# Reordered transfers, fold and transposes in a feed-forward, attention, feed-forward kernel on one core

### Which function is being tuned?

```
def _L0_attn_ref(x, W_qkv, b_qkv, W_out, b_out):
    qkv = x @ W_qkv + b_qkv
    q, k, v = jnp.split(qkv, 3, axis=2)
    ...                                     # to (B, N, 16 heads, 16)
    energy = jnp.einsum('bqhe,bkhe->bqhk', q, k)
    attn = jax.nn.softmax(energy, axis=-1) / sqrt(E)
    out = jnp.einsum('bihv,bvhd->bihd', attn, v)
    return out.reshape(B, N, E) @ W_out + b_out
...
x = x + 0.5 * _L0_ffn_ref(_layernorm(x), ...)
x = x + _L0_attn_ref(_layernorm(x), ...)
x = x + 0.5 * _L0_ffn_ref(_layernorm(x), ...)
```

### What does the change do?

In the first block the sixteen small bias transfers go from the weight loads to behind the rows of the first four pairs, with a semaphore of their own; the scaled bias of queries and keys is made later. The fold of the biases goes from the middle of the slot update to the end of the block, and its operands get buffers of their own. The statistics of attention's first batch are taken after 20 tiles of the add-back instead of 24, and its two transposes are issued by ScalarE's queue instead of SyncE's. In attention's opening all projections of the third group come before the first maxima, and the load of the second batch comes after the layout of three groups. In attention's inner order the store of the inverse and its spread are two calls, and in the middle of a batch the maxima's rows are issued between them.

```diff
             raw_qk = raw[:, 0:2 * KT * D].rearrange("p (k n) -> p k n", k=KT)
-            raw_v, raw_o = [raw[:, (2 + i) * KT * D:(3 + i) * KT * D].rearrange("p (k n) -> p k n", k=KT) for i in range(2)]
-            b_v_wide = raw[:, 4 * KT * D:4 * KT * D + KT * P].rearrange("p (k n) -> p k n", k=KT)
+            raw_v = raw[:, 2 * KT * D:3 * KT * D].rearrange("p (k n) -> p k n", k=KT)
+            if attn_weights is not None:
+                raw_o, b_v_wide = sb("raw_o", [P, KT, D], F32, own)[:, :, :], sb("b_v_wide", [P, KT, P], F32, own)
...
                     sp.dma_start(raw_qk, w_qkv[:, 0:2 * D].rearrange("(k p) n -> p k n", p=P)).then_inc(c.raw_loaded, 16)
+
+                def load_bias():
+                    b_qkv = attn_weights[1]
                     for i in range(2):
                         for g in range(GROUPS):
                             src = b_qkv[i * D + g * 64:i * D + (g + 1) * 64].rearrange("(j e d o) -> e d j o", j=2, e=2, o=1)
                             for e in range(2):
-                                sp.dma_start(c.b_raw[64 * i + 32 * e:64 * i + 32 * e + 32, g:g + 1], src[e]).then_inc(c.raw_loaded, 16)
+                                sp.dma_start(c.b_raw[64 * i + 32 * e:64 * i + 32 * e + 32, g:g + 1], src[e]).then_inc(c.b_raw_loaded, 16)
...
                     if attn_weights is not None and p == RP - 1:
+                        load_bias()
                         sp.wait_ge(c.weight_low, 18)
-                        sp.wait_ge(c.fold_ready, 1)
                     load(p)
...
                 if attn_weights is not None:
-                    sp.wait_ge(y_ready[1], QP)
-                    for part, made in ((0, c.xn_high), (1, c.xn_low)):
-                        sp.wait_ge(made, 1)
-                        sp.dma_start_transpose(c.xn_parts[:, part].rearrange("p t k n -> p (t k) n"),
-                                               c.x_parts[:, part].rearrange("p t d -> p (t d)")).then_inc(c.xn_turned, 16)
-                    sp.wait_ge(c.xn_turned, 32)
+                    sp.wait_ge(c.b_raw_loaded, 16 * 4 * GROUPS)
...
                 gate_inputs(0, range(MT))
                 gate_inputs(1, (0, 1))
-                if attn_weights is not None:
-                    fold_bias()
                 queries_keys(0)
                 values(0)
                 scores(0)
                 slots_again(0)
-                if attn_weights is not None:
-                    pe.wait_ge(c.b_o_ready, 1)
                 gate_inputs(1, range(2, MT))
...
                 back(*range(10, PAIRS * TILES))
+                if attn_weights is not None:
+                    fold_bias()
...
                 update(0, 1)
-                if attn_weights is not None:
-                    take_fold()
                 candidate(1, 0)
...
-                    add_back(*range(12, 24))
+                    add_back(*range(12, 20))
                     first_statistics()
-                    add_back(*range(24, PAIRS * TILES))
+                    add_back(*range(20, PAIRS * TILES))
+                    take_fold()
...
-                    pool.wait_ge(c.raw_loaded, 16 * (5 + 4 * GROUPS))
+                    pool.wait_ge(c.raw_loaded, 16 * 5)
...
-                    pool.tensor_scalar(c.b_qk[:, :], c.b_raw[:, :], QK_SCALE, None, ALU.mult).then_inc(c.raw_scaled, 1)
-                    pool.wait_ge(c.raw_scaled, 4)
+                    pool.wait_ge(c.raw_scaled, 3)
...
                 slot_rstd(1)
                 if attn_weights is not None:
+                    pool.wait_ge(c.b_raw_loaded, 16 * 4 * GROUPS)
+                    pool.tensor_scalar(c.b_qk[:, :], c.b_raw[:, :], QK_SCALE, None, ALU.mult).then_inc(c.raw_scaled, 1)
                     first_rstd()
                     first_low()
...
+                def first_turn():
+                    for part, made in ((0, c.xn_high), (1, c.xn_low)):
+                        act.wait_ge(made, 1)
+                        act.dma_start_transpose(c.xn_parts[:, part].rearrange("p t k n -> p (t k) n"),
+                                                c.x_parts[:, part].rearrange("p t d -> p (t d)")).then_inc(c.xn_turned, 16)
+                    act.wait_ge(c.xn_turned, 32)
+
                 if attn_weights is not None:
                     first_load()
                     first_normalise()
+                    first_turn()
...
-    opening = [("qk", i) for i in range(8)] + [("v", i) for i in range(TT)] + [("max", v) for v in range(3)]
-    for i in range(4):
-        opening += [("qk", 8 + i), ("max", 3 + i)]
-    opening += [("max", v) for v in range(7, SW)] + [("turn_max", 0)] + [("max", v) for v in range(SW, AHEAD)]
+    opening = [("qk", i) for i in range(8)] + [("v", i) for i in range(TT)] + [("qk", 8 + i) for i in range(4)]
+    opening += [("max", v) for v in range(SW)] + [("turn_max", 0)] + [("max", v) for v in range(SW, AHEAD)]
...
-            def spread(b, b0, n):
+            def keep_inverse(n):
+                sp.wait_ge(inv_ready, n + 1)
+                sp.dma_start(inv_rows[n % KT].rearrange("h (r t) -> (h r) t", t=P), inverse[:, n % KT, :]).then_inc(inv_stored, 16)
+
+            def spread(n):
 
                 kt = n % KT
-                made, kept = count_of(b, lambda i: n + KT * (i - b0) + 1), count_of(b, lambda i: 16 * (n + KT * (i - b0) + 1))
-                sp.wait_ge(inv_ready, made)
-                sp.dma_start(inv_rows[kt].rearrange("h (r t) -> (h r) t", t=P), inverse[:, kt, :]).then_inc(inv_stored, 16)
-                sp.wait_ge(inv_stored, kept)
+                sp.wait_ge(inv_stored, 16 * (n + 1))
...
+            lay_out(0, 0, 0)
+            lay_out(0, 0, 1)
+            unit_rows_in()
+            lay_out(0, 0, 2)
             load_x(1)
-            lay_out(0, 0, 0)
-            unit_rows_in()
-            lay_out(0, 0, 1)
-            lay_out(0, 0, 2)
             max_rows(0)
...
                 if b > 0:
-                    spread(b, b, KT * b - 1)
+                    keep_inverse(KT * b - 1)
+                    spread(KT * b - 1)
                 max_rows(W + 2)
...
-                spread(b, b, KT * b)
+                keep_inverse(KT * b)
                 max_rows(W + 5)
+                spread(KT * b)
```

More of the change, by code:

```diff
@@ L60, in build_shared @@
     c.xn_high, c.xn_low, c.xn_turned = sem("xn_high"), sem("xn_low"), sem("xn_turned")
-    c.raw_loaded, c.raw_scaled, c.weight_high, c.weight_low = sem("raw_loaded"), sem("raw_scaled"), sem("weight_high"), sem("weight_low")
+    c.raw_loaded, c.b_raw_loaded, c.raw_scaled, c.weight_high, c.weight_low = sem("raw_loaded"), sem("b_raw_loaded"), sem("raw_scaled"), sem("weight_high"), sem("weight_low")
     c.b_v_wide_ready, c.fold_ready, c.b_o_ready = sem("b_v_wide_ready"), sem("fold_ready"), sem("b_o_ready")
@@ L1438, in _ @@
             pack(B - 1, B - 1, NG * B - 1)
-            spread(B - 1, B - 1, KT * B - 1)
+            keep_inverse(KT * B - 1)
+            spread(KT * B - 1)
             sp.wait_ge(y_added, TT * B)
```

### What did one profiled run look like?

The page is one execution under the profiler, slowest core; times in us unless marked ns, Lnnn a source line. Parts: engine busy times, 40 slices in busy tenths (PEclk is TensorE's granted clock), DMA queues, the critical chain, the costliest instruction groups (busy, mean ns, idle before and its releaser), DMA issues. The chain is left out here.

```text
span 3544.9 us, 61065 instructions
## 1 busy us (share of the span) xinstructions
PE 3284.6 (93%) x22602; PEld 1165.1 (33%) x22602; DVE 2999.2 (85%) x4463; ACT 2715.1 (77%) x5346; POOL 1074.2 (30%) x1026
## 2 busy tenths in 40 slices
PE   6987799999999999999999999999999999985997
PEld 4644222222222223232222222322222222213654
DVE  6855789998999998989999989999989998954865
ACT  5841388888888888888888888888888888884840
POOL 2430133333333232323232423333333322213410
PEclk8998799999999999999999999999999999997998
DMA  4337221313131212122222222222222222113336
GB/s 130 96 134 274 51 67 32 79 32 79 32 79 34 77 39 74 42 74 46 69 54 60 56 56 56 56 56 56 55 56 56 56 44 55 32 38 116 96 121 261
DMA packets 184779, 263.32 MB, mean 74 GB/s; under 512 B 96340, under 2 KB 137108, under 8 KB 170148
## 3 DMA queue, kind: packets, MB, share of 16 engines
q1 hardware_dynamic: 181860, 257.33, 25.6%
q10 hardware_dynamic: 2624, 2.10, 0.2%
HBM read 121.91 MB, written 51.38 MB: 49 GB/s over the span
## 5 line engine op out<-in xcount | busy, mean ns | idle before, releaser
L1569 DVE TENSOR_REDUCE attn_part_max<-attn_ps 128x2 f32<-128x1024 f32 x2048 | 2444.1, 1221 | 249.4 <-PE attn_ps L1672 215.4
L1781 ACT ACTIVATE attn_probs<-attn_ps 128x512 f32<-128x512 f32 x4096 | 2163.0, 599 | 398.6 <-PE attn_ps L1685 398.5
L1685 PE MATMUL attn_ps<-attn_q_rows,attn_k_rows 50*128 50x512 f16 x4096 | 1264.5, 386 | 69.6 <-DMA attn_q_rows<-attn_max_parts 31.9
L1672 PE MATMUL attn_ps<-attn_k_rows,attn_q_rows 48*128 48x512 f16 x4096 | 1137.1, 388 | 20.1 <-DVE attn_part_max L1569 15.8
L1699 PE MATMUL attn_ps<-attn_probs,attn_v_ones 128*32 128x512 f32 x8192 | 1103.3, 611 | 0.7 <-ACT attn_probs L1781 0.7
L1685 PEld LDWEIGHTS attn_ps<-attn_q_rows,attn_k_rows 50*128 50x128 f16 x4096 | 308.4, 94 | 1367.5 <-ACT attn_probs L1781 1221.3
L1461 POOL CAST attn_max_parts<-attn_max_whole 16x128 f16<-16x128 f32 x128 | 35.7, 279 | 1244.5 <-ACT attn_max_whole L1729 1244.5
L1672 PEld LDWEIGHTS attn_ps<-attn_k_rows,attn_q_rows 48*128 48x128 f16 x4096 | 226.0, 94 | 157.9 <-DVE attn_part_max L1569 132.3
L1699 PEld LDWEIGHTS attn_ps<-attn_probs,attn_v_ones 128*32 128x32 f32 x8192 | 161.7, 108 | 251.6 <-issue 153.1
L1634 PE MATMUL attn_ps<-attn_shared,attn_w_qk 128*128 128x256 f16 x1536 | 215.1, 278 | 22.5 <-PEq L26 22.5
L1506 POOL TENSOR_TENSOR attn_x_res<-attn_x_res,attn_y_sb 128x256 f32<-128x256 f32 x128 | 93.7, 733 | 297.9 <-ACT attn_y_sb L1758 261.9
(11 more groups left out here) (176 smaller groups left out, 2531.8 us busy)
## 6 DMA issues: line engine op xcount, KB each, us to landing
attn_q_rows<-attn_parts SPq DMA_DIRECT2D x384, 64.0 KB, 2.2
attn_k_rows<-attn_parts SPq DMA_DIRECT2D x384, 64.0 KB, 2.2
ffn_x_ring<-in_L_attn_x SPq DMA_DIRECT2D x16, 1024.0 KB, 8.2
ffn_x_back<-in_L_attn_x SPq DMA_DIRECT2D x16, 1024.0 KB, 14.2
after_first_ffn<-ffn_x_back SPq DMA_DIRECT2D x16, 1024.0 KB, 12.4
attn_o_packed<-attn_o_sb SPq DMA_DIRECT2D x256, 64.0 KB, 2.3
attn_inv_wide<-inverse_denominators SPq DMA_DIRECT2D x32, 512.0 KB
attn_x_res<-after_first_ffn SPq DMA_DIRECT2D x16, 1024.0 KB, 6.5
```

The source lines that it names most:

```text
L1569: dve.tensor_reduce(part_max[:, G % 2, j, :, t, half], pair, AX.X, ALU.max).then_inc(dve_emptied, 1)
L1672: last = pe.matmul(ps[:, bank + e, :], q_rows[rows_e, G % NG, j, t * P:(t + 1) * P], k_rows[rows_e, G % NG, j, half * HALF:(half + 1) * HA ...
L1685: pe.matmul(ps[:, bank, :], k_rows[rows_e, G % NG, h // 2, kt * P:(kt + 1) * P], q_rows[rows_e, G % NG, h // 2, half * HALF:(half + 1) * H ...
L1781: act.activation(probs[:, quad % NQ, h, :], bank_of(s, b0), ACT.Exp, scale=1.0 / (SCALE * SCALE)).then_inc(act_emptied, 1)
```

### How fast was the old version?

| | |
|---|---|
| median of 3 runs | 3550.03 us (3543.61 to 3556.38) |
| profiled execution: time, span | 3546.7 us, 3544.9 us |
| granted TensorE clock, mean | 0.967 of full speed |
| TensorE busy | 3284.6 us (93%) |
| VectorE busy | 2999.2 us (85%) |
| ScalarE busy | 2715.1 us (77%) |
| GpSimd busy | 1074.2 us (30%) |
| stores of the rows in the first block, median from issue to landing | 12.4 us |
| issue of the maxima's rows, median of one | 496 ns |

### What was predicted before the run?

TensorE was taken to set the pace in attention, where most of the gain was expected. The terms 30 + 7.5 + 4 + 2.5 gave 44 us of 3550, so 3506 us, range 3492 to 3523, chance of faster 0.94.

### What happened to the run time?

Run time went down by 1.4%.

| | before | after |
|---|---|---|
| median | 3546.82 us (4 runs, 3541.54 to 3556.38) | 3496.99 us (4 runs, 3496.17 to 3498.53) |
| profiled execution: time, span | 3546.7 us, 3544.9 us | 3497.35 us, 3495.5 us |
| TensorE busy | 3284.6 us | 3265.2 us |
| granted TensorE clock, mean | 0.967 | 0.974 |

The kernel is faster by 49.8 us, a ratio of 0.9857 (95% interval 0.9834 to 0.988). Forecast were a gain of 44 us and a time of 3506 us; the forecast time was taken from the median of the first three runs, 3550.0 us, and a fourth put it at 3546.8.

A forecast was written before the change was run, and what follows sets the result against it.

The forecast's parts named there:

- The size of that term: Attention's batches: rows issued ahead of the broadcast land about 3 us sooner, saving 30 of 31.9 us of TensorE waits.
- The fold in the middle of the slot update: First feed-forward block: with the fold moved to the end, VectorE's 7.66 us wait goes, saving 7.5 us.
- The transposes at the end of the block: Boundary to attention: transposes issued earlier from the other queue; the last store then ends the block, saving 4 us.
- issued earlier from the other queue they no longer end last: Boundary to attention: the transposes finish before the last store, so the block ends at about 354 instead of 358.
- The opening: Attention's opening: four projections moved ahead fill TensorE's 4.15 us wait and the reductions run unbroken, saving 2.5 us.
- The way to the other side: No gain, 3548 us: rows still late behind the 1 MB store; transposes and later load eat the start's 14 us.

### Why the forecast held, and which of its terms did not

**Main cause.** The gain comes from issuing the maxima's rows of mid-batch ahead of the 512 KB broadcast of the inverse instead of behind it, in one queue. That edit alone took the kernel from 3548.4 to 3507.9 us, a gain of 40.5 us where the whole change gained 49.8. The forecast named this cause, and it is shown: with the old order and the broadcast cut to 32 KB the waits went as well (3494.0 us), though the queue issued the same transfers in the old order and the rows no earlier than in the kernel before. The Trainium skill's page "DMA: Bandwidth & Descriptors", section "Queues, rings and completion order", says that each DMA engine consumes the descriptors of a ring in order; the runs agree, a 2 KB transfer behind 512 KB landed late enough to hold TensorE 2.1 us.

**The size of that term.** Forecast were 30 us, from 31.9 us of TensorE's idle time in 15 waits, taken as one a batch from the second on. The batches gave 37.0 us. Two errors lay in the term; they pulled in opposite directions, and that they cancel in part is luck. One of the 15 waits, of 6.0 us, lies in the first batch and stayed; only 14 with 25.9 us went. And a wait was priced at its length alone. After nine of the 14 waits the granted clock fell to its lower level, 1.2 of 2.4 GHz, for some microseconds, and the eight matmuls of one sum of the values took 1.94 instead of 1.07 us. Those nine batches gained 11 us beyond their waits; the five without a fall gained the wait and no more. Without the waits no fall is on record in these batches, neither after the change nor with the rows' order alone changed; with the rows put back behind the broadcast the waits and ten falls came back, and the kernel took 3539.0 us. The Trainium skill's page "TensorE: Matmul & The Clock Gate", section "Part 1: The HAM clock gate", says that the array runs at one of these two clocks by how busy it has recently been; the trace agrees as to the two levels, but waits of the same 2.1 us had the clock fall once and stay once. What decides that was not tried.

**The fold in the middle of the slot update.** Forecast 7.5 us, from VectorE's wait for the fold, which waited for GpSimd's scaling and that for sixteen small bias transfers; in the profiled execution 10.1. VectorE's wait of 7.66 us went as forecast. The rest goes with TensorE's clock again: it had stood idle 5.6 us for the fold, and its mean granted clock from 232 to 244 us was 0.72 before and 1.00 after. The first of the two lines is before, the second after (busy us and instructions of each engine; the granted clock stands third from the end):

```profile
232.00:244.00 12.00, 6.67 (x11) 2.66 (x12) 3.44 (x4) 0.94 (x2) 10.60 (x10) 0.72 1.01 402
```

```profile
232.00:244.00 12.00, 12.00 (x63) 7.44 (x63) 6.37 (x13) 2.82 (x5) 10.97 (x23) 1.00 1.01 422
```

This surplus is not steady: two kernels with the same first block, those with the rows behind the full and behind the short broadcast, ran at 0.88 of the clock from 218 to 232 us and needed 114.3 and 116.0 us for this stretch, against 112.2. So the changes of this stretch are worth 6 to 10 us. No run moved the fold alone.

**The transposes at the end of the block.** Forecast 4 us, measured 0.4. The step that failed is "issued earlier from the other queue they no longer end last". They still do. The DMA engines are full with stores until about 343 us, the transposes' small packets pass one for one between the large ones, and 0.83 of their 1.05 MB moves in the eight microseconds from 342 us. The first of the two transposes, issued at 322.46 us, holds ScalarE's queue until 342.83, so the second is issued only when the stores run dry. With the transposes put back behind the stores on SyncE's queue the kernel took 3496.1 us and attention started 20.5 us after the last add-back, against 20.8 with the new queue and 21.2 before. The Trainium skill's page "DMA: Bandwidth & Descriptors", section "Queues, rings and completion order", says that an engine takes turns between its queues packet by packet; the trace agrees, with 894 packets of one queue and 850 of the other in 16 us.

**The opening.** Forecast 2.5 us, measured 2.5. The larger part, 2.1 us, is that VectorE's sixteen reductions of the maxima run as one, in 18.2 instead of 20.2 us. The projections moved ahead filled the wait for the first rows (4.15 to 0.81 us), but as they now stand ahead of the first maxima themselves, the first reduction starts only 0.5 us sooner. No run changed the opening alone, and over the kernels of all runs this stretch takes 37.0 and 38.0 us with the old order and 35.0 to 35.5 with the new.

**The way to the other side.** That the rows would still be late behind the batch's 1 MB store did not come about: in the second batch they are issued as soon as GpSimd has made them, 4.0 us after the inverse's store, which stands behind the 1 MB one in the queue, and no wait follows. Nor did the later load of the second batch hold up its statistics: the first batch takes 175.8 us before and 175.7 after.

So 30 + 7.5 + 4 + 2.5 = 44 us was right to 6 us because two terms were too small by 7 and 2.6 us and one too large by 3.6. The cause of the main term was right; that the sum came so close is in part luck.

### What carries over to other kernels?

Where the pacing engine waits for a small transfer, look at what was issued ahead of it in the same queue, and at the bytes, not only at when it was issued: here moving 8 KB ahead of 512 KB was worth 40 us over the whole kernel, with the issue itself only about 1 us sooner in a batch. Price a repeated short wait of TensorE by the stretch it sits in, with and without it, since the clock can fall behind it. Moving a transfer of small packets to another queue did not hurry it here, while the first queue filled the DMA engines with large ones.

### What was not expected of the hardware?

After waits of 1.4 to 2.5 us the granted clock fell in nine of 14 cases, and this cost 0.6 to 2.4 us each beyond the wait; after the other five waits, of 0.9 to 2.1 us, it did not. The transposes by DMA moved 0.22 MB in 16 us beside full stores and 0.83 MB in 8 us once these ran dry.
